# Projections of a query pair grouped in one turn of the first attention, values in the other

### Which function is being tuned?

```python
q_lat = rmsnorm(hidden_states @ q_a_w, q_a_norm_w)
q = (q_lat @ q_b_w).reshape(b, s, H, QKD).transpose(0, 2, 1, 3)
...
scores = (einsum('bhqd,bhkd->bhqk', q_nope, k_nope) + einsum('bhqd,bhkd->bhqk', q_pe, k_pe)) * QKD ** (-0.5)
...
scores = where(mask[:, None], scores, -inf)      # top-128 mask and causal
attn = softmax(scores, axis=-1)
out = einsum('bhqk,bhkd->bqhd', attn, v).reshape(b, s, H * VD)
return out @ o_w
```

### What does the change do?

Four query projections are made ahead instead of three. In even turns TensorE does scores, products with the values (of the pair two before), transposes; in odd turns scores, transposes, and then projection of queries, of output, of queries, of output. VectorE takes the reciprocal of the turn before as the first thing of each turn, ahead of the mask. ScalarE copies the attended values first, in even turns, ahead of the copy of the transposes and of the exponentials, and copies both query projections last in odd turns. GpSimd and VectorE follow the same grouping. The loop has one turn more.

```diff
--- before.py
+++ after.py
@@ -443,9 +443,9 @@
             m.then_inc(sem("oproj"), 1)
 
         misc_free = (sem("fold_o"), 2)
-        for u in range(3):
+        for u in range(4):
             q_project(u)
-        for i in range(N + 5):
+        for i in range(N + 6):
             c, t = divmod(i, NT)
             if i < N:
                 scores(i)
@@ -456,19 +456,22 @@
                 if t in (10, 12):
                     tensor_fold_o(c + 1, t // 12, misc_free)
                     misc_free = (sem("fold_o"), 2 * (c + 1) + t // 12 + 1)
+            if i % 2 == 0 and 4 <= i < N + 4:
+                attend(i - 4)
+                attend(i - 3)
             if 2 <= i < N + 2:
                 p_transpose(i - 2)
-            if i + 3 < N:
-                q_project(i + 3)
-            if 4 <= i < N + 4:
-                o_project(i - 4, misc_free)
-                if i - 4 < (NC - 1) * NT:
-                    misc_free = (sem("acc"), i - 3)
-                else:
-                    misc_free = (sem("attn_added"), (i - 4) % NT + 1)
-            if 2 <= i < N + 2 and i % 2:
-                attend(i - 3)
-                attend(i - 2)
+            if i % 2:
+                for k in range(2):
+                    if i + 3 + k < N:
+                        q_project(i + 3 + k)
+                    o = i - 5 + k
+                    if 0 <= o < N:
+                        o_project(o, misc_free)
+                        if o < (NC - 1) * NT:
+                            misc_free = (sem("acc"), o + 1)
+                        else:
+                            misc_free = (sem("attn_added"), o % NT + 1)
         attention_done(pe)
 
     def tensor_down(s, half):
@@ -887,14 +890,16 @@
                     scalar_fold_pe(c + 1)
                 if t in (10, 12):
                     scalar_fold_o(c + 1, t // 12)
+            if i % 2 == 0 and 4 <= i < N + 4:
+                attended(i // 2 - 2)
             if 2 <= i < N + 2:
                 p_transposed(i - 2)
-            if i + 3 < N:
-                q_latent(i + 3)
             if i < N:
                 exps(i)
-            if 2 <= i < N + 2 and i % 2:
-                attended(i // 2 - 1)
+            if i % 2:
+                for u in (i + 3, i + 4):
+                    if u < N:
+                        q_latent(u)
         attention_done(act)
 
     def scalar_ffn():
@@ -1269,11 +1274,13 @@
             dve.tensor_scalar(X[:, t, :], X[:, t, :], mv[:, t % 4, 0:1], rstd[:, t % 4, :], ALU.subtract,
                               ALU.mult).then_inc(sem("attn_normed"), 1)
 
-        for u in range(3):
+        for u in range(4):
             rotate(u)
         topk_left = list(range(TOPK_STEPS))
-        for i in range(N + 5):
+        for i in range(N + 6):
             c, t = divmod(i, NT)
+            if 1 <= i <= N:
+                divide(i - 1)
             if i < N:
                 mask_and_max(i)
                 for n in topk_left[2 * i:2 * i + 2]:
@@ -1285,17 +1292,17 @@
                     vector_fold_pe(c + 1)
                 if t in (10, 12):
                     vector_fold_o(c + 1, t // 12)
-            if 1 <= i <= N:
-                divide(i - 1)
-            done = i - 5 - (NC - 1) * NT
+            if i % 2 == 0 and 4 <= i < N + 4:
+                attended(i // 2 - 2)
+            done = i - 6 - (NC - 1) * NT
             if 0 <= done < NT:
                 normalise(done)
-            if i + 3 < N:
-                rotate(i + 3)
-            if 4 <= i < N + 4:
-                o_project(i - 4)
-            if 2 <= i < N + 2 and i % 2:
-                attended(i // 2 - 1)
+            if i % 2:
+                for k in range(2):
+                    if i + 3 + k < N:
+                        rotate(i + 3 + k)
+                    if 0 <= i - 5 + k < N:
+                        o_project(i - 5 + k)
         attention_done(dve)
 
     order = [u for m in range(FM) for u in (m, FM + m, 2 * FM + m)]
@@ -1582,7 +1589,7 @@
             pool.wait_ge(sem("q_turned"), u + 1)
             if p >= 2:
                 pool.wait_ge(sem("scores"), 2 * p - 2)
-            if u >= 4:
+            if u >= 4 and u % 2 == 0:
                 pool.wait_ge(sem("prob"), u - 3)
             pool.tensor_tensor(qT[p % 2][KVR:P, 2 * hp:2 * hp + 2, :], r1[u % 2][KVR:P], r2[u % 2][KVR:P],
                                ALU.add).then_inc(sem("q_pe"), 1)
@@ -1590,20 +1597,23 @@
         def divide(i):
             nk = P * (i % 2 + 1)
             pool.wait_ge(sem("rsum"), i + 1)
-            pool.wait_ge(sem("q_pe"), min(i + 4, N))
+            pool.wait_ge(sem("q_pe"), min(4 + (i + 1) // 2 * 2, N))
             p = prob[i % 3][:, :, 0:nk]
             pool.tensor_tensor(p, p, rsum[i % 3][:].unsqueeze(2).broadcast_to([P, HC, nk]), ALU.mult).then_inc(sem("prob"), 1)
 
-        for u in range(3):
+        for u in range(4):
             rotate(u)
-        for i in range(N + 5):
+        for i in range(N + 6):
             if 1 <= i <= N:
                 divide(i - 1)
-            if i + 3 < N:
-                rotate(i + 3)
-            if (NC - 1) * NT + 4 <= i < N + 4:
-                pool.wait_ge(sem("q_pe"), min(i + 4, N))
-                gpsimd_rstd(i - 4 - (NC - 1) * NT)
+            if i % 2:
+                for u in (i + 3, i + 4):
+                    if u < N:
+                        rotate(u)
+                for o in (i - 5, i - 4):
+                    if (NC - 1) * NT <= o < N:
+                        pool.wait_ge(sem("q_pe"), min(i + 5, N))
+                        gpsimd_rstd(o - (NC - 1) * NT)
         attention_done(pool)
 
     def gpsimd_ffn():
```

### What did one profiled run look like?

How to read it: one execution, slowest core, us unless ns; L and a number is a source line. 1 busy time by engine, 2 the same in 40 slices (tenths; PEclk the granted TensorE clock), 3 DMA queues, 4 the chain that set the end, 5 groups by cost and what they waited for, 6 DMA issues and landing times.

```text
span 1890.3 us, 28706 instructions
## 1 busy us (share of the span) xinstructions
PE 1764.2 (93%) x9792; PEld 1321.9 (70%) x9792; DVE 1407.0 (74%) x3735; ACT 931.3 (49%) x2312; POOL 557.8 (30%) x435
## 2 busy tenths in 40 slices
PE   8999978999999999999997899999988999999986
PEld 7878767788878888888875566777765655555532
DVE  2788888888788887878897988788866666666642
ACT  2232234666666666666664655455524444444441
POOL 0000003454444544444553331111230222221223
PEclk9999988999999999999999999999989999999987
DMA  6000003101010101020000440010022222212200
GB/s 193 23 23 12 12 2 132 46 1 46 1 46 1 45 1 46 1 65 1 1 1 12 112 125 1 1 34 1 1 51 52 58 63 63 54 29 52 57 14 17
DMA packets 48140, 70.74 MB, mean 37 GB/s; under 512 B 7701, under 2 KB 28726, under 8 KB 47996
## 3 DMA queue, kind: packets, MB, share of 16 engines
q1 hardware_dynamic: 47996, 68.91, 12.7%
HBM read 45.26 MB, written 4.23 MB: 26 GB/s over the span
## 4 chain that ended last, share of the span: by engine, by line
PE 64%; DVE 14%; issue 3%; ACT 2%; POOL 1%; DMA 1%; DVEq 0%; SPq 0%; ACTq 0%; POOLq 0%
PE PS L402 8%; PE PS L425 4%; PE PS L414 4%; PE PS L685 4%; PE PS L706 3%; PE PS L715 3%; PE PS L608 3%; PE PS L653 3%; PE PS L674 3%; PE PS L440 3%; PE PS L441 3%; PE PS L442 3%; PE PS L523 2%; PE PS L524 2%; PE PS L384 1%
## 5 line engine op out<-in xcount | busy, mean ns | idle before, releaser
L1595 POOL TENSOR_TENSOR prob<-prob,rsum 128x512 f32<-128x512 f32 (+1 forms) x128 | 190.6, 1489 | 223.2 <-DVE rsum L1250 223.2
L866 ACT ACTIVATE prob<-prob,nmax 128x128 f32<-128x128 f32 (+1 forms) x512 | 225.1, 442 | 8.3 <-DVE nmax L1244 8.3
L1562 POOL TENSOR_TENSOR rstd<-stat,minus_half 128x1 f32<-128x1 f32 x64 | 37.5, 585 | 621.6 <-DVE stat L1136 621.6
L1478 DVE TENSOR_REDUCE gmax<-PS 128x2 f32<-128x512 f32 x256 | 164.8, 684 | 75.2 <-PE PS L653 74.3
L1587 POOL TENSOR_TENSOR qT<-r 64x512 f32<-64x512 f32 x128 | 162.9, 1273 | 152.5 <-DVE r L1232 151.2
L402 PE MATMUL PS<-kT,qT 128*128 128x128 f32 (+1 forms) x1024 | 197.1, 336 | 3.4 <-POOL qT L1587 2.3
L1026 ACT ACTIVATE gp<-PS 128x512 f32<-128x512 f32 x256 | 138.7, 595 | 122.7 <-PE PS L674 122.5
L402 PEld LDWEIGHTS PS<-kT,qT 128*128 128x128 f32 x1024 | 160.7, 192 | 43.2 <-issue 26.3
L873 ACT ACTIVATE pT<-PS 128x512 f32<-128x512 f32 (+1 forms) x128 | 104.1, 813 | 154.8 <-PE PS L414 153.9
L1244 DVE CUSTOM_DVE_ANT_0 prob<-PS,mask 128x128 f32<-128x128 f32 (+1 forms) x512 | 151.8, 353 | 18.1 <-PE PS L402 17.7
L523 PE MATMUL PS<-x1h,ints 128*128 128x512 f32 x352 | 149.3, 424 | 16.5 <-ACT up L924 7.4
(11 more groups left out here) (183 smaller groups left out, 4249.6 us busy)
## 6 DMA issues: line engine op xcount, KB each, us to landing
wt_o<-in_o_w SPq DMA_DIRECT2D x8, 1024.0 KB, 7.6
qs<-qhi SPq DMA_DIRECT2D x64, 128.0 KB, 2.3
packed<-in_qpack SPq DMA_DIRECT2D x33, 128.0 KB, 2.2
packed<-zeros SPq DMA_DIRECT2D x33, 128.0 KB, 3.0
XT<-in_xT SPq DMA_DIRECT2D x8, 512.0 KB, 3.8
wq_i<-in_wq_i SPq DMA_DIRECT2D x4, 1024.0 KB, 10.6
wt_qn<-in_qnT SPq DMA_DIRECT2D x8, 512.0 KB, 3.6
X<-in_x SPq DMA_DIRECT2D x4, 1024.0 KB, 10.0
```

The source lines that it names most:

```text
L866: ins = act.activation(p, p, ACT.Exp, bias=nmax[i % 3][:, h:h + 1], scale=-1.0, accum_out=psum_[i % 3][:, h:h + 1])
L1478: dve.tensor_reduce(gmax[t % 2][:, :, p2, g], PS[:, GS + a_, :].rearrange("p (h n) -> p h n", h=2), AX.X, ALU.max, negate=True).then_inc(s ...
L1595: pool.tensor_tensor(p, p, rsum[i % 3][:].unsqueeze(2).broadcast_to([P, HC, nk]), ALU.mult).then_inc(sem("prob"), 1)
```

### How long did it take before?

| what | value |
|---|---|
| median of three runs | 1892.39 us |
| profiled execution, its own time | 1891.91 us |
| its span | 1890.3 us |
| PE busy in the span | 1764.2 us (93%) |
| DVE, ACT, POOL busy | 1407.0, 931.3, 557.8 us |
| stretch 500 to 580 us: PE busy, DVE, ACT, POOL | 80.00, 64.53, 51.54, 38.45 us |
| its granted clock of PE | 1.00 |
| stretch 980 to 990 us (last chunk): PE, DVE | 9.03, 9.54 us of 10 |
| L1230, L1231, L1232 (turning the queries, DVE), mean of one | 695, 695, 691 ns |
| L1265 (adding an output to X, DVE), mean of one | 688 ns |

### Did it help?

The kernel now needs 3.0% more time.

The changed kernel takes 1948.49 us (median of 4 runs, 1945.84 to 1949.12) against 1891.47 us before (4 runs, 1888.92 to 1893.4). The ratio is 1.030, with a 95% interval of 1.0282 to 1.0317: 57.0 us slower. The profiled execution has a span of 1947.5 us.

The account below looks back on a forecast made before the run. TensorE bounded the attention before; the change closes a loop through all engines. Pairs 23 us, folds 14, last chunk about 6, first turns and extra turn about 3: 46 us, 43 kept, giving 1935 us (1912 to 1955).

Parts of the forecast that it names:

- main mechanism: Attention pairs: the second output projection waits for VectorE's first addition, behind turning the first queries (2.11 us), sharing one bank.
- the pair's term: Attention pairs: the loop sums to 11.15 us, 0.41 more than 10.74; for 56 pairs 23 us.
- the saving on TensorE: Attention pairs: fewer changes between kinds of matmul and gaps around the products with the values save about 0.3 us a pair.
- the route of the loop: Attention pairs: through ScalarE's copies and exponentials, VectorE's reciprocal, odd mask, turning and addition, to the second output projection; 11.15 us.
- The size of the wait: Ahead of the second output projection: TensorE waits some 0.7 us a pair.
- the even scores: TensorE's scores in an even turn, first step of the loop: 0.86 us, half of 1.73.
- The folds: In 28 pairs a fold waits about 0.5 us for the bank, until the second addition ends: 14 us.
- The last chunk: Last chunk of the attention, where VectorE is at 9.54 of 10 us: loses about 6 us.
- The first pairs and the extra turn: Top-k steps of the first turns and the extra turn of the loop: about 3 us lost.
- The opposite side: Early exponentials or first addition keep TensorE full; 0.3 us a pair gained 64 times, 1873 us; chance of faster 0.07.

### Why the forecast held, and which of its terms did not

The forecast was slower, 1935 us in a range of 1912 to 1955, by a sum of 46 us cut to 43; measured are 57 us, 1948.49 us. Direction, range and main mechanism held. The size of the pair's term, the saving on TensorE and the route of the loop did not.

**The main cause is one PSUM bank that two output projections of a turn share.** The forecast said that the second output projection has to wait until VectorE has added the first, behind 2.11 us of turning the first queries. In the changed kernel all 56 pairs of the first seven chunks wait there, and a plain pair takes 11.34 us instead of 10.74. With the second output projection in a bank of its own, and every list in the same order, the kernel took 1903.65 us, 14.3 over the 1889.32 of the kernel before on the same chip, where the changed kernel is 57.0 over its own; a chunk took 90.03 us instead of 96.33 (before the change 89.92). The same second bank in the kernel before gave 1889.38 against 1889.32 us. So about 43 of the 57 us are this wait and the folds' wait for the same bank.

**The size of the wait held, by luck.** Forecast were some 0.7 us a pair, as 0.41 us that the pair grows and 0.3 us that TensorE saves. The trace shows 0.59 us of standing and 0.09 of a slower first output projection after it (1.47 against 1.38 us), together 0.68; but they are 0.60 us of growth and 0.08 of saving. One term was too small and the other too large by nearly the same amount.

**The growth of a pair was mis-sized.** The pair is as long as the loop that passes through the addition: forecast 11.15 us, measured 11.34, so it grows by 0.60 us and not by 0.41. Over 56 pairs that is 11 us of what the forecast lacked. Of its terms the even scores were set at half of the odd ones, 0.86 us; they take 0.99, in the kernel before (645.90 to 646.89 us) as in the changed one. From the addition's end to the second output projection it is 0.14 us and not 0.07, and the turning starts 0.10 us behind the odd mask; the exponentials, which begin 0.1 us before the copy ahead of them has ended, give some of it back.

**The saving on TensorE was mis-sized too.** The forecast credited 0.3 us a pair for fewer changes between kinds of matmul. Without the wait and the restart the pair would be 11.34 - 0.68 = 10.66 us, 0.08 below the 10.74 of before. One step from transposes to projections went (0.08) and the gap ahead of the values (0.09), but the even transposes, which now stand ahead of scores, take 0.49 us to the next start instead of 0.36, and the even scores keep their 0.99 us in either place. While the loop sets the pair, this saving only makes the wait longer.

**The route of the loop was wrong, though near.** The forecast closed its loop through ScalarE: copies, exponentials, reciprocal, odd mask, turning. The trace shows the chain staying on TensorE through odd scores, odd transposes and the first query projection; the turning starts at 680.28 us, when that projection is released, about 0.1 us after the odd mask has ended (680.18). With the reciprocal put back behind the mask, VectorE had 0.50 us to spare ahead of the turning instead of 0.10; the pair stayed at 11.36 us and the kernel at 1951.73. The two routes differ by so little that the sum, 11.15 us, came out near the measured 11.34. That too was luck; the same sum would have misled anyone who tried to mend the kernel at ScalarE.

**The folds held roughly.** The forecast gave 0.5 us for each of 28 folds of weights, which use the same bank. The trace shows 0.34 us of waiting in 27 of them. Per chunk the difference is 96.32 - 89.92 = 6.4 us; 8 pairs at 0.60 are 4.8, which leaves 1.6, or 0.40 on average for each of four folds. That is 11 us instead of 14.

**The last chunk held in size.** The forecast gave it 6 us, as VectorE is nearly full there. From its first even scores to those of its last pair the changed kernel takes 6.7 us more (973.71 to 1058.37 us, before 926.40 to 1004.32). Three pairs in its middle take 13.07, 13.07 and 13.20 us, and before the change 10.83, 11.82 and 11.99. With the second bank two of them took the same 13.07 and 13.20 us (975.92 to 988.99 to 1002.19), so the bank doesn't set them, though TensorE waits for it there too, 0.44 us a pair. Ahead of the odd scores TensorE waits 1.48 us for the even mask:

```profile
1025.38 1.97 PE L402 MATMUL PS<-kT,qT 128*128 128x256 f32 x8 [1.48 <-DVE nmax L1249]
```

The addition and the layer norm's first part take 1.9 us of VectorE's list behind each turning, where the addition alone takes 0.7 in the other chunks. Odd scores, odd transposes and first projection (1.8 + 0.8 + 1.3) and then twice turning, addition and layer norm (2 x 4.0), reciprocal and even mask (1.0) close a loop of about 13.1 us (some 0.2 for releases). Before, VectorE could turn one projection while TensorE scored the next tile. This is read from the timeline and from the run with the second bank; no run removed the layer norm's work.

**The first pairs and the extra turn.** Forecast were 3 us for both. The extra turn alone takes that much: from the even scores of the last pair to the last output it is 25.60 us, and 22.34 before. The first scores to the first output fold took 4.4 us more; five pairs and two folds at the sizes above would make 3.8 of it. But the waits there are of another kind: TensorE stands for 9.6 us in three places for a mask (2.77, 5.23 and 1.59 us), against 1.1 us in one before, and has only three waits for an addition. With the second bank the stretch was still 2.0 us longer than before. No run took these waits apart, so their cause stays open.

The opposite side that the forecast named, TensorE staying full with 0.3 us a pair gained, did not come about even with the bank wait gone: 1903.65 us is still slower than before, by 0.72%.

### What carries over to other kernels?

When two jobs that share one buffer are moved into one turn, the buffer's release has to be followed on the engine that frees it: what stands ahead of the release in that engine's list becomes the second job's wait. Spread over two turns, the same bank cost nothing here (1889.32 us with one bank, 1889.38 with two). Draw the loop with every engine's list, find all routes of nearly its length, and test the one that is to be mended: here two lay 0.1 us apart. Grouping jobs also makes the follower's list lumpy, and an engine with slack on average can still be the one that ends the wait: VectorE was busy 61.93 of 80 us in the middle.

### What did the runs show of the hardware?

VectorE's normalisation (a tensor_scalar with one SBUF input and fp32, L1274) takes 0.55 us alone and 1.41 us when it starts while GpSimd's division runs:

```profile
1024.99 1.89 POOL L1602 TENSOR_TENSOR prob<-prob,rsum 128x1024 f32<-128x1024 f32 x1
...
1025.76 1.41 DVE L1274 TENSOR_SCALAR X<-X,mv,rstd 128x512 f32<-128x512 f32 x1
...
1028.77 0.55 DVE L1274 TENSOR_SCALAR X<-X,mv,rstd 128x512 f32<-128x512 f32 x1
```

It ends at 1027.17, 0.29 us after the division (1026.88). In the kernel before, twelve of the sixteen began some 0.16 us ahead of GpSimd's instruction and took 0.52 us. The rounding differences of a fold (L1086) whose two inputs lie in SBUF took 2.13 us instead of 0.42 where they began 0.04 us behind a division; in the kernel before, their longest was 0.43. The operations with a PSUM input, such as the turning at 0.69 us or the differences of an output fold at 0.69 us, keep their time beside GpSimd. The Trainium skill, page "SBUF — State Buffer", section "Who interferes with whom", says that VectorE and GpSimd have one pair of ports in common, taken for a whole instruction, so that the second to come blocks; it counts tensor_scalar in its two-port modes and operations with two SBUF inputs among those that need it. The trace agrees, with 1.41 against 0.55 us. It cost little here: the next reciprocal (1027.09) starts 0.17 us behind the end of the exponentials (1026.92), which it had to wait for anyway.

A TensorE that had stood for 0.44 us by the profile starts slowly: the first output matmul behind the wait is 0.47 us long and the next starts 0.31 us later, where in an unbroken row it is 0.40 and 0.23 to 0.24. The granted clock stayed at 1.00, its upper level (2.4 GHz), with TensorE busy 75.57 of 80 us.
